# Decays of a selective scan in PSUM, rows of B by DMA, and one order of slots for all engines

**Profile.** How to read it: one execution, slowest core, us unless ns; L and a number is a source line. 1 busy time by engine, 2 the same in 40 slices (tenths; PEclk the granted TensorE clock), 3 DMA queues, 4 the chain that set the end, 5 groups by cost and what they waited for, 6 DMA issues and landing times. The chain is left out here.

```text
span 6429.1 us, 72705 instructions
## 1 busy us (share of the span) xinstructions
PE 4553.8 (71%) x19248; PEld 3133.2 (49%) x19248; DVE 5544.6 (86%) x6960; ACT 2878.2 (45%) x4592; POOL 4978.9 (77%) x3017
## 2 busy tenths in 40 slices
PE   4666667775777667876678866778667785777767
PEld 2444445564455544555445544455445563455545
DVE  3988889988999879998899888998889988999872
ACT  2544434454444444444444444445444454444521
POOL 4998987788777888778877788877877788777851
PEclk7787779887899788987889887898779887898878
DMA  1000000000000000000000000000000000000000
GB/s 52 1 7 16 2 20 11 22 12 18 14 17 15 18 22 3 20 14 18 21 10 13 17 15 21 10 22 9 14 21 11 23 9 20 14 17 14 11 21 19
DMA packets 77633, 101.60 MB, mean 16 GB/s; under 512 B 14056, under 2 KB 65256, under 8 KB 75792
## 3 DMA queue, kind: packets, MB, share of 16 engines
q1 hardware_dynamic: 77200, 96.62, 4.8%
HBM read 71.37 MB, written 25.21 MB: 15 GB/s over the span
## 5 line engine op out<-in xcount | busy, mean ns | idle before, releaser
L1024 POOL TENSOR_TENSOR binp<-dub,bbc 128x512 f32<-128x512 f32 x2048 | 3562.8, 1769 | 325.1 <-DVE hst L1270 263.1
L711 PE MATMUL hT<-ident,hst 128*128 128x128 f32 x8192 | 1394.4, 342 | 1165.8 <-DVE hst L1270 1165.5
L711 PEld LDWEIGHTS hT<-ident,hst 128*128 128x128 f32 x8192 | 1269.2, 181 | 1389.9 <-issue 956.9
L873 ACT ACTIVATE decay<-dtb,aneg 128x512 f32<-128x512 f32 x2048 | 1369.6, 716 | 996.3 <-DVE hst L1270 847.2
L1270 DVE TENSOR_TENSOR_SCAN hst<-decay,binp 128x512 f32<-128x512 f32 x1024 | 1633.8, 1596 | 190.7 <-POOL binp L1024 116.8
L1270 DVE TENSOR_TENSOR_SCAN hst<-decay,carry,binp 128x512 f32<-128x512 f32 x1024 | 1624.7, 1587 | 163.3 <-ACT decay L873 128.7
L1254 DVE SCALAR_TENSOR_TENSOR acc<-hT,ct,acc 128x512 f32<-128x512 f32 x2048 | 1474.8, 720 | 0.0
L654 PE MATMUL side<-wexp,h2T 128*128 128x384 f32 x1900 | 697.8, 513 | 37.9 <-DVE bufh L1206 37.5
L654 PEld LDWEIGHTS side<-wexp,h2T 128*128 128x128 f32 x1900 | 374.7, 203 | 319.0 <-issue 118.8
L570 PE MATMUL side<-upad,diag 128*128 128x512 f32 x1024 | 492.0, 625 | 33.6 <-POOL diag L970 32.3
L1206 DVE SCALAR_TENSOR_TENSOR bufh<-side,rw,bufh 128x192 f32<-128x192 f32 x891 | 310.0, 405 | 92.1 <-PE side L654 87.3
(11 more groups left out here) (198 smaller groups left out, 5886.9 us busy)
## 6 DMA issues: line engine op xcount, KB each, us to landing
wexp<-in_wqkv SPq DMA_DIRECT2D x64, 384.0 KB, 3.1
hyt<-partial_scratch SPq DMA_DIRECT2D x128, 128.0 KB, 2.1
bufx<-in_x SPq DMA_DIRECT2D x8, 1024.0 KB, 5.7
partial_scratch<-bufx SPq DMA_DIRECT2D x8, 1024.0 KB, 5.2
partial_scratch<-hyt SPq DMA_DIRECT2D x64, 128.0 KB, 1.7
wexp<-in_wo SPq DMA_DIRECT2D x8, 1024.0 KB, 4.9
out<-ft SPq DMA_DIRECT2D x64, 128.0 KB, 1.7
modp<-mod_scratch SPq DMA_DIRECT2D x8, 384.0 KB, 6.0
```

Of the source, the lines that this page charges most:

```text
L711: mm = pe.transpose(hT[t][:, j * P:(j + 1) * P], hst[:, i % 2, j, t * P:(t + 1) * P], ident[:])
L873: act.activation(decay[:, r % RING, :], dtb[:, s % 2, j, :], ACT.Exp, scale=aneg[s // 2][:, j, n:n + 1]).then_inc(s_dec, 1)
L1024: pool.tensor_tensor(binp[:, r % RING, :], dub[:, s % 2, j, :], bbc[:, i % 2, :], ALU.mult)\
```

**Starting point.**

| | before |
|---|---|
| measured time, median of 3 | 6430.49 us (6426.77 to 6432.51) |
| span of the profiled execution | 6429.1 us |
| VectorE (DVE) busy | 5544.6 us, 86% |
| GpSimd (POOL) busy | 4978.9 us, 77% |
| TensorE (PE) busy | 4553.8 us, 71% |
| ScalarE (ACT) busy | 2878.2 us, 45% |
| DMA | 101.60 MB, 16 GB/s over the span |

**Reference program.**

```python
def step(h, ins):
    dt_t, u_t, B_t, C_t = ins
    h = jnp.exp(dt_t[..., None] * A) * h + (dt_t * u_t)[..., None] * B_t[:, None, :]
    y_t = jnp.einsum('bdn,bn->bd', h, C_t)
    return (h, y_t)
```

**Modification.** The decays go to three PSUM banks instead of four SBUF tiles, and the banks for turned states go from four to two; the bank for spreading B is no longer there. The unit's 16 rows of B are stored to DRAM once, and each is read back by a DMA that spreads it over the partitions, into a ring of four rows, two steps ahead. The split of B into bf16 parts, the spreading matmuls and ScalarE's copies are left out. A batch element is now walked in 256 slots of one scan each instead of 64 steps: ScalarE and GpSimd work two slots ahead of the scan, TensorE turns one tile of the state per slot, and the pieces of each row of the table are dealt to four slots by weights.

```diff
+SLOTS = STEPS * J
+DLEAD = 2
+BLEAD = 2
+DRING = 3
+HRING = 2
+BROWS = 4
...
+        cost = {w: WEIGHT.get(w.rstrip("+-").partition(":")[0].partition(".")[0], 1) for w in row}
...
+                at = min(J - 1, J * (2 * sofar + cost[w]) // (2 * whole))
...
-        hT = [ctx.enter_context(nc.psum_tensor(f"hT{i}", [P, 512], F32)) for i in range(UT)]
-        bps = ctx.enter_context(nc.psum_tensor("bps", [P, 512], F32))
+        hT = [ctx.enter_context(nc.psum_tensor(f"hT{i}", [P, 512], F32)) for i in range(HRING)]
+        dec = [ctx.enter_context(nc.psum_tensor(f"dec{i}", [P, 512], F32)) for i in range(DRING)]
...
 # sync
+            def b_store(b, s, *_):
+                sp.wait_ge(tk_["X"], done(b, 4, s))
+                sp.dma_start(b_d[s % 2], xd[R_B:R_B + NS, :]).then_inc(s_bst, 16)
+
+            def core(b, r, seg):
...
+                wait_apart(sp, (s_bst, 16 * done(b, 4, i // NS)), (s_in, done(b, SLOTS, J * (i - BROWS) + J - 1)))
+                sp.dma_start(brow[:, i % BROWS, :],
+                             b_d[(i // NS) % 2, i % NS:i % NS + 1, :].partition_broadcast(P)
+                             .rearrange("p a t -> p (a t)")).then_inc(s_brow[i % BROWS], 16)
...
 # tensor
-            def turn(b, i):
-
-                need(pe, s_scan, done(b, 4 * STEPS, 4 * i + 3))
-                for t in range(UT):
-                    need(pe, s_acc, done(b, 4 * STEPS, 4 * (i - 1) + t))
-                    for j in range(J):
-                        mm = pe.transpose(hT[t][:, j * P:(j + 1) * P], hst[:, i % 2, j, t * P:(t + 1) * P], ident[:])
-                    mm.then_inc(s_turn, 1)
...
-                    pe.matmul(bps[:], pick[:, m:m + 1].to_broadcast([XR, P]), bparts[:, (nxt // NS) % 2, :],
-                              start=True, stop=True).then_inc(s_bp, 1)
...
+            def turn(b, q):
+
+                i, t = q // J, q % J
+                need(pe, s_scan, done(b, SLOTS, J * i + J - 1))
+                need(pe, s_acc, done(b, SLOTS, q - HRING))
+                for j in range(J):
+                    mm = pe.transpose(hT[q % HRING][:, j * P:(j + 1) * P], hst[:, i % 2, j, t * P:(t + 1) * P], ident[:])
+                mm.then_inc(s_turn, 1)
+
+            def core(b, r, seg):
+                if seg != "prologue" and not (seg == "first" and r < J - 1):
+                    turn(b, r - (J - 1))
...
 # scalar
-                        act.activation(decay[:, r % RING, :], dtb[:, s % 2, j, :], ACT.Exp,
-                                       scale=aneg[s // 2][:, j, n:n + 1]).then_inc(s_dec, 1)
...
-                    act.activation(bbc[:, nxt % 2, :], bps[:], ACT.Copy).then_inc(s_bc, 1)
...
+                need(act, s_scan, scans_before(b, r))
+                act.activation(dec[r % DRING][:], dtb[:, s % 2, j, :], ACT.Exp,
+                               scale=aneg[s // 2][:, j, n:n + 1]).then_inc(s_dec, 1)
...
 # gpsimd
-                    pool.tensor_tensor(binp[:, r % RING, :], dub[:, s % 2, j, :], bbc[:, i % 2, :], ALU.mult)\
-                        .then_inc(s_in, 1)
+                pool.tensor_tensor(binp[:, r % RING, :], dub[:, s % 2, j, :], brow[:, i % BROWS, :], ALU.mult)\
+                    .then_inc(s_in, 1)
...
 # vector
-                    dve.tensor_tensor_scan(hst[:, i % 2, j, :], decay[:, r % RING, :], binp[:, r % RING, :], first,
-                                           ALU.mult, ALU.add).then_inc(s_scan, 1)
+                dve.tensor_tensor_scan(hst[:, i % 2, j, :], dec[r % DRING][:], binp[:, r % RING, :], first,
+                                       ALU.mult, ALU.add).then_inc(s_scan, 1)
```

More of the change, by code:

```diff
@@ L38 @@
 QW = 3 * HD
-ROWS_OF = (("C", "B", "B", "dt", "dt", "B"), ("dt", "B", "B", "C", "C", "B"))
-R_B = (16, 32, 80)
-R_DT, R_C, XR = (64, 0), (0, 64), 96
+ROWS_OF = (("C", "B", "dt"), ("dt", "B", "C"))
+R_B, XR = 16, 48
+R_DT, R_C = (32, 0), (0, 32)
 EPS = 1e-5
@@ L86 @@
 # unit 0
- 0| bl:3.0- bl:3.1- dg:1.0 U:1.0 yT:3.0- bl:3.2- yT:3.1-
- 1| bl:3.3- yo:3.0- yT:3.2- yo:3.1- yT:3.3- l_ld- yo:3.2- yo:3.3- l_st- Z:0.0
+ 0| bl:3.0- bl:3.1- dg:1.0 U:1.0
+ 1| yT:3.0- bl:3.2- yT:3.1- bl:3.3- yo:3.0- yT:3.2- yo:3.1- yT:3.3- l_ld- yo:3.2- yo:3.3- l_st- Z:0.0
  2| l_pw- l_n.0- Z:0.1
@@ L95 @@
  8| g_ld l_gt- w_ld.0- dg:1.4 q.0- sl:1
- 9| X:1 Xr:1 q.1- Xm:1 Xl:1
+ 9| X:1 bs:1 q.1-
 10| bl:0.0 D:1.0 D:1.1 D:1.2
@@ L112 @@
  8| q.15- w_ld.4- V:2.3 dg:2.4 q.16- yT:0.2 sl:2
- 9| X:2 q.17- yo:0.1 q.18- Xr:2 Xm:2 yo:0.2 bl:0.3 Xl:2 q.19- yT:0.3 w_ld.5-
+ 9| X:2 q.17- yo:0.1 q.18- bs:2 yo:0.2 bl:0.3 q.19- yT:0.3 w_ld.5-
 10| D:2.0 D:2.1 D:2.2 yo:0.3 q.20- C:2
@@ L120 @@
 # unit 2
- 0| Z:1.3 zs:1 q.26- yT:1.0 dg:3.0
- 1| U:3.0 q.27- bl:1.1 yT:1.1
+ 0| Z:1.3 zs:1 q.26- dg:3.0
+ 1| yT:1.0 U:3.0 q.27- bl:1.1 yT:1.1
  2| w_ld.7- U:3.1 yo:1.0 q.28- yo:1.1 q.29- bl:1.2
@@ L131 @@
 10| OT.2- V:3.3 E.3- dg:3.4 FO.2- sl:3 PT.3- Z:2.1 PV.3-
-11| X:3 Xr:3 M.3- Xm:3 yo:1.2 S.4- Xl:3
+11| X:3 bs:3 M.3- yo:1.2 S.4-
 12| E.4- D:3.0 D:3.1 D:3.2 OT.3-
@@ L151 @@
 12| V:0.3+ dg:0.4+ sl:0+
-13| X:0+ W:0.0+ p_base.1+ Xr:0+ Xm:0+ Xl:0+
+13| X:0+ W:0.0+ p_base.1+ bs:0+
 14| D:0.0+ D:0.1+ p_base.2+ D:0.2+ D:0.3+ sp:0+
-15| p_base.3+ ad:0.0+ dm:0.0+ W:0.1+ ad:0.1+ dm:0.1+ C:0+ W:0.2+ ad:0.2+ W:0.3+ dm:0.2+ ad:0.3+ dm:0.3+ yo:2.3
+15| p_base.3+ ad:0.0+ dm:0.0+ / ad:0.1+ dm:0.1+ W:0.1+ / ad:0.2+ dm:0.2+ W:0.2+ C:0+ / ad:0.3+ dm:0.3+ W:0.3+ yo:2.3
 """
+WEIGHT = {"U": 17, "V": 34, "W": 9, "X": 34, "C": 4, "D": 9, "Z": 17, "yT": 5, "yo": 17, "p_T": 5, "l_T": 5,
+          "l_lg": 30, "q": 26, "a_T": 5, "S": 10, "PT": 5, "PV": 5, "OT": 9, "FO": 34}
 def spread(text):
-    steps = []
+    rows = []
     for line in text.splitlines():
@@ L165, in spread @@
         if head.strip():
-            steps.append([])
-        for w in row.split():
+            rows.append([])
+        rows[-1] += row.split()
+    assert len(rows) == STEPS, len(rows)
+    slots = []
+    for row in rows:
+        four = [[] for _ in range(J)]
+        at = 0
+        cost = {w: WEIGHT.get(w.rstrip("+-").partition(":")[0].partition(".")[0], 1) for w in row}
+        whole, sofar = sum(cost.values()), 0
+        for w in row:
+            if w == "/":
+                at += 1
+                continue
             db = {"+": 1, "-": -1}.get(w[-1], 0)
@@ L170, in spread @@
             st, _colon, s = name.partition(":")
-            steps[-1].append((st, db, int(s or 0), int(k or 0)))
-    assert len(steps) == STEPS, len(steps)
-    return steps
+            if "/" not in row:
+                at = min(J - 1, J * (2 * sofar + cost[w]) // (2 * whole))
+                sofar += cost[w]
+            four[at].append((st, db, int(s or 0), int(k or 0)))
+        slots += four
+    return slots
 def alone(pieces):
@@ L200, in plan @@
         if name == "epilogue":
-            tenants += ["scan"] * UT
+            tenants += ["scan"] * (HRING + DRING)
         banks = len(tenants)
@@ L243, in tile_of, with program @@
     return NT - 1 - (UT * half + k) if back else UT * half + k
-def program(nc, a, out, mod_d, hy_d):
+def program(nc, a, out, mod_d, hy_d, b_d):
     with ExitStack() as ctx:
@@ L253, in program @@
         wx = [sb(f"wx{i}", [P, J, XR]) for i in range(2)]
-        wdt2 = sb("wdt2", [R_DT[0] + RANK, DI])
+        wdt2 = sb("wdt2", [XR, DI])
         wdt = [wdt2[r:r + RANK, :] for r in R_DT]
@@ L269, in program @@
         one = sb("one", [P, 1])
-        pick = sb("pick", [XR, NS], BF16)
-        part = sb("part", [XR, 2])
-        decay = sb("decay", [P, RING, UL])
         binp = sb("binp", [P, RING, UL])
@@ L276, in program @@
         acc = sb("acc", [P, 2, UT, DI])
-        bbc = sb("bbc", [P, 2, UL])
+        brow = sb("brow", [P, BROWS, UL])
         carry = sb("carry", [P, J, NS])
@@ L286, in program @@
         xd = sb("xd", [XR, UL])
-        bparts = sb("bparts", [XR, 2, UL], BF16)
         ct = sb("ct", [P, 2, UT, NS])
@@ L363, in program @@
         s_out = [sem("out_stored0"), sem("out_stored1")]
-        s_bp, s_bc, s_dec, s_in = sem("b_spread"), sem("b_copied"), sem("decay_ready"), sem("input_ready")
+        s_dec, s_in = sem("decay_ready"), sem("input_ready")
+        s_bst, s_brow = sem("b_stored"), [sem(f"b_row_in{i}") for i in range(BROWS)]
         s_scan, s_turn, s_acc, s_car = sem("scanned"), sem("state_turned"), sem("readout_added"), sem("carried")
@@ L395, in wait_apart, with ahead, scans_before @@
                 need(eng, sm, v)
+        def ahead(b, r, lead, seg):
+            r += lead
+            if r < 0 or (r >= SLOTS and seg == "last"):
+                return None
+            return (b, r) if r < SLOTS else (b + 1, r - SLOTS)
+        def scans_before(b, r):
+            d = DRING if r >= DRING else next(d for d in range(1, SLOTS) if (r - d) % SLOTS % DRING == r % DRING)
+            return b * SLOTS + r - d + 1
         def holder(tenant, b):
@@ L420, in pieces @@
                     if st in stages:
```

(161 more changed lines are left out.)

2 lines of the change are left out of this document (removed).

**Effect.** Change in run time: +6.2%.

The changed kernel takes 6829.36 us (median of four, 6827.45 to 6829.82) against 6429.96 before (median of four): ratio 1.062, 95% interval 1.061 to 1.064. It is 399 us slower, although VectorE and GpSimd have become much less busy.

The account below looks back on a forecast made before the run. VectorE was taken to bound the kernel where the change acts, busy 5544.6 of 6429.1 us. Less 700 us of scans and 50 more, new waits offsetting idle time saved: 6430 - 700 - 50 = 5680 us, range 5400 to 6050.

Parts of the forecast that it names:

- 700 us less scan time on VectorE: VectorE's 2048 scans: one operand moved to PSUM, about 1.25 us each, 0.34 us less, 700 us saved, all on the path.
- 50 us of small things: A 50 us saving in the sum, not itemised; two small VectorE operations a unit were to go too.
- the new waits set equal to the idle time saved: Waits from the finer order's smaller slack, counted as roughly the idle time saved; VectorE idled 354 us before scans.
- scans and products disturbed each other: VectorE scans and GpSimd products slow each other when both read two SBUF operands; scans 1.21 us alone, 1.86 overlapped.
- Products on GpSimd: GpSimd's 2048 products: fall to about 1.3 us each, 0.47 less, 960 us in all, mostly off the path.
- two banks, the turn that waits for the scan of its own slot: TensorE: two banks of turned states, and pieces behind a turn awaiting the same slot's scan, leave less slack; no separate size.
- VectorE's idle time before the scans: VectorE: its 354 us of idle time before scans should shrink as GpSimd's products get faster; no size for the shrinkage.
- the strongest way to the other side: Rival: the order costs VectorE 1.5 us in each of 512 steps, 770 us, giving 6500 us; no chance stated.
- The rows of B by DMA: Rows of B fetched by DMA: said to have two steps of lead; no cost given.

**Why the prediction was wrong.**

The prediction was 5680 us, from 700 us less scan time on VectorE and 50 us of small things, with the new waits set equal to the idle time saved. The kernel took 6829 us against 6430 before.

**The main cause of the slowdown is the order of slots: VectorE uses the result of a TensorE matmul in the same slot in which TensorE makes it, and TensorE has no lead in that slot.** Its turn stands at the head of the slot and waits for VectorE: for the read-out that frees one of only two banks, or, in one slot of four, for the scan of that very slot. VectorE then waits for the matmuls behind the turn. Letting VectorE do its pieces one slot later, with all else as changed, gave 5940 us instead of 6829: 889 us, more than the whole loss.

**Right: scans and products disturbed each other, and a PSUM operand ends that.** Scans went from 1.59 us to 1.21 and 1.27, predicted 1.25; their total from 3258.5 to 2545.1 us, 713 us less against the 700 predicted. Products on GpSimd went from 1.77 to 1.27 us, predicted 1.3. With VectorE's pieces one slot later the kernel took 5940 us with the decays in PSUM and 6736 us with them in SBUF, so the place of the decays was worth 795 us there.
The Trainium skill says this in "SBUF — State Buffer", section "Who interferes with whom": a VectorE instruction with two SBUF inputs contends with a GpSimd instruction that reads SBUF, and one with at most one SBUF input, outside the modes in which VectorE uses two ports, does not. By that rule a scan with one operand in PSUM is left alone, and the trace agrees: over all 2048 scans the longest without a carry (a starting state from the half before) took 1225 ns and the longest with one 1286, against up to 2356 before.

**Wrong: that the new waits would about equal the idle time saved.** This was the step that failed. It named the right parts (two banks, the turn that waits for the scan of its own slot) and then gave them no size of their own. VectorE's idle time before the scans did shrink as thought, from 354 us to 176. But its idle time as a whole rose from 885 to 2000 us: 939 us of the rise lie before three groups that take TensorE's results (the additions of the experts' projections, of a unit's output and of the attention's output, 164 to 1103 us), and 197 us before the read-outs, which had waited for nothing before. The rest is spread over smaller groups. With VectorE's pieces one slot later the same sum comes out with a much smaller term: VectorE is busy 750 us less than in the kernel before, as much as the 700 and 50 of the prediction, and idle 261 us more, which makes about 5940 us. So even there the new waits were more than the idle time saved.

**What an order was worth could have been read from the kernel before.** There TensorE had the time of four scans and four read-outs, some 9 us (an estimate from their means, 1.59 and 0.72 us), for the turns of a step and its matmuls before VectorE asked for them, and VectorE waited 92 us before the largest group of the additions of the experts' projections, 606 us after the change. After the change TensorE is let go by the read-out of the slot before, or by the scan of its own slot. Until VectorE asks, it has from there a scan, a read-out (1.9 us together) and VectorE's pieces of the slot before, or the read-out alone (0.7 us), for a turn of 0.6 us and a projection of 2.75 us. In one stretch of the changed kernel's timeline, where TensorE also had 3.5 us of matmuls of the slot before to finish, this left VectorE 3.48 us of idle time in one slot, and TensorE 2.78 us in the next.

**The side on which it could fall was named, and priced too low.** As the strongest way to the other side the prediction let the order cost VectorE 1.5 us in each of 512 steps, 770 us, and gave 6500 us for it; its own terms, 5680 and 770, make 6450. The extra idle time is 1116 us, 2.2 us a step.

**In the order of slots the two banks are the smaller part.** With three banks of turned states and two of decays the kernel took 6517 us (one run), 312 us less than with two and three. With four banks of turned states and the decays in SBUF, but in the order of slots, it took 7108 us (one run), so more banks alone don't mend the order: with the decays in SBUF too, but two banks and VectorE's pieces one slot later, it took 6736 us, 372 us less. In the other direction, the old order of steps on the new memory took 7483 us: four turns in a row on two banks made TensorE wait 2005 us for read-outs. The two banks and the order therefore can't be priced one apart from the other.

**TensorE's clock adds to it.** TensorE is busy 4885 us after 4554, though 512 matmuls were taken out: the mean granted clock, as a share of full speed, fell from 0.837 to 0.800, and the projections' matmuls went from 513 to 561 ns. In the kernel with VectorE one slot later, with the same TensorE work, the clock is 0.854 and the same matmul takes 503 ns. Only VectorE's order differs between the two, so the slower clock followed from the order and was not the origin. Of the 889 us that the one slot gives back, TensorE's busy time makes 417 and its idle time 470; how much of them is the clock's own was not separated.

**The rows of B by DMA held nothing up that the trace shows.** The transfers of 256 KB landed in 3.4 us in the median (7.0 at most) with two steps of lead, and GpSimd's products, which read the rows, idled 1465 us for scans and 4 us for all else.

What stays open: why the order of slots, with VectorE later and the decays in SBUF (6736 us), is still 306 us behind the kernel before. Two banks, a ring of three decays instead of four, the rows of B by DMA, and what remains of the waits all lie in that difference.

**What to carry to other kernels.**

When the busy time of the bounding engine is to be cut, price the order that comes with it as its own term: for each result that the engine takes from another, count the time between the earliest moment at which the maker can start and the moment at which it is asked for, and set it against the making. In a software pipeline with one order for all engines, try the user of a result at least one slot behind its maker: here that slot was worth 889 us. Where two engines read SBUF side by side, an operand's place (PSUM or SBUF) can matter almost as much, 795 us here: look at the spread of one instruction's durations, not only at its mean.

**What the hardware showed that was not expected.**

A scan without a carry takes 1211 ns in the median with its decay in PSUM. In the kernel before, with both operands in SBUF, the 138 such scans that ran with no GpSimd instruction beside them took 1204 to 1225 ns (mean 1210), and the 886 others 1656 in the mean. So the PSUM operand itself costs nothing that can be seen here, and the 0.38 us between the means over all scans without a carry, 1596 and 1211 ns, came only with GpSimd at work beside them. The slowing also reached work on GpSimd that the change doesn't touch: the 128x1024 products of attention and weights went from 2301 to 1901 ns each, and took 2293 again with the decays back in SBUF.
